# Feed-forward stage of a fused block: transpositions through a float32r view of the normalized tiles

**Profiler page.** One profiled execution on the slowest core, in us unless ns is written; L12 is line 12 of the kernel. 1 busy time (PEld: TensorE's weight loads), 2 busy tenths in 40 slices (PEclk: granted clock), 3 DMA queues, 4 the chain that ended last, 5 costly groups with the idle time before them and its releaser, 6 DMA issues. The chain is left out here.

```text
span 1419.6 us, 32205 instructions
## 1 busy us (share of the span) xinstructions
PE 1344.6 (95%) x9880; PEld 1129.9 (80%) x9880; DVE 1216.5 (86%) x4125; ACT 1001.3 (71%) x2327; POOL 999.5 (70%) x1559
## 2 busy tenths in 40 slices
PE   6999999999999997999799999699999999999994
PEld 3877788877888777999666667599999999999984
DVE  7998899989989884888799998667888888888997
ACT  3888888888888886565467776346677766776773
POOL 4999999999999996444388888334555555655574
PEclk9999999999999999999899999799999999999997
DMA  9999999999999999788699995211222232222213
GB/s 218 229 252 253 254 249 251 258 255 254 243 255 258 257 243 296 269 293 306 169 281 301 300 300 177 94 45 51 84 75 75 75 87 78 75 77 79 84 45 89
DMA packets 357530, 267.48 MB, mean 188 GB/s; under 512 B 60432, under 2 KB 332722, under 8 KB 357362
## 3 DMA queue, kind: packets, MB, share of 16 engines
q1 hardware_dynamic: 355800, 264.76, 70.0%
q10 hardware_dynamic: 1290, 0.46, 0.2%
q0 software_dynamic: 272, 0.21, 0.1%
HBM read 171.02 MB, written 94.37 MB: 187 GB/s over the span
## 5 line engine op out<-in xcount | busy, mean ns | idle before, releaser
L1558 ACT ACTIVATE hT<-psH_d,b 128x512 f32<-128x512 f32 x288 | 197.9, 689 | 154.7 <-PE psH_d L1598 154.6
L675 PE MATMUL psZ_a<-w_all,xT_a 128*128 128x128 f32 x1728 | 229.9, 276 | 0.0
L675 PE MATMUL psZ_a<-w_all,xT_block 128*128 128x384 f32 x576 | 214.0, 495 | 5.2 <-DVE low_ab L744 5.1
L675 PEld LDWEIGHTS psZ_a<-w_all,xT_a 128*128 128x128 f32 x1728 | 209.8, 192 | 2.3 <-ACT xT_a L583 2.1
L599 ACT ACTIVATE sig_a<-psZ_a 128x256 f32<-128x256 f32 (+1 forms) x360 | 153.8, 427 | 79.2 <-PE psZ_a L675 49.5
L611 POOL TENSOR_SCALAR shared<-shared,coefs_early 128x128 f32<-128x128 f32 x468 | 204.7, 460 | 0.0
L662 PE MATMUL psT_a<-ident,shared 128*128 128x128 f32 x1152 | 186.1, 274 | 3.7 <-issue 2.1
L662 PEld LDWEIGHTS psT_a<-ident,shared 128*128 128x128 f32 x1152 | 141.0, 142 | 54.9 <-issue 26.7
L1252 DVE TENSOR_SCALAR shared<-shared,coef 128x128 f32<-128x128 f32 x288 | 179.2, 681 | 1.6 <-POOL xh_b L1632 1.6
L1625 POOL TENSOR_TENSOR u_d<-u_d,gamma 128x512 f32<-128x512 f32 x72 | 94.1, 1307 | 117.4 <-ACT u_d L1541 116.0
L1632 POOL TENSOR_TENSOR xh_b<-shared,b 128x512 f32<-128x512 f32 x72 | 93.5, 1298 | 105.0 <-DVE ffn_sum L1693 103.8
(11 more groups left out here) (234 smaller groups left out, 3165.1 us busy)
## 6 DMA issues: line engine op xcount, KB each, us to landing
shared<-in_x_dram SPq DMA_DIRECT2D x48, 512.0 KB, 5.7
scratch_xT<-xT_block SPq DMA_DIRECT2D x36, 512.0 KB, 5.2
shared<-scratch_xT SPq DMA_DIRECT2D x36, 512.0 KB, 5.0
scratch_x<-x_c SPq DMA_DIRECT2D x36, 512.0 KB, 4.0
shared<-scratch_x SPq DMA_DIRECT2D x36, 512.0 KB, 3.4
shared<-in_x_dram SPq DMA_DIRECT2D x48, 256.0 KB, 5.2
shared<-L_conv_protein_pair_dram SPq DMA_DIRECT2D x24, 512.0 KB, 6.8
shared<-in_L_conv_l_pair_dram SPq DMA_DIRECT2D x24, 512.0 KB, 9.1
```

What stands on the lines that cost most here:

```text
L675: ins = nc.tensor.matmul(out, turned_x(G, i, t0, size)[:, j * P:j * P + P], rhs[i], start=True, stop=True)
L1558: nc.scalar.activation(hT[:, S % 2, f, :], psH[:, f, :], ACT.Gelu, bias=s["b1"][:, f:f + 1]).then_inc(gelued, 1)
```

**Timings so far.**

| what | value |
|---|---|
| time, median of 3 runs | 1424.18 us (1422.3 to 1426.06) |
| span of the profiled execution | 1419.6 us |
| TensorE matmul busy | 1344.6 us, 95% |
| TensorE weight load busy | 1129.9 us, 80% |
| VectorE busy | 1216.5 us, 86% |
| ScalarE busy | 1001.3 us, 71% |
| GpSimd busy | 999.5 us, 70% |

**Computes.**

```python
t = _to_tokens(x)                       # 36864 tokens x 128 channels
n = _ln_t(t)                            # seen by the stage as one batch
rw = routing(mean over tokens of n)     # one pair of experts for all tokens
h = gelu(n @ W1[e] + b1[e])             # for both chosen experts, 2 x 256 hidden
out = sum_e w[e] * (h @ W2[e] + b2[e])
t = t + _layer_norm(out + n, gamma, beta)
```

**Modification.** The identity is also written as a float32r tensor by GpSimd in the setup, and TensorE's first wait is raised by one for it. A second tensor of type float32r is laid at the address of `shared`, and the transpositions of the feed-forward stage read the normalized tiles through it, with the float32r identity and the PSUM bank seen as float32r. VectorE goes on writing the tiles as float32 through the first tensor. The transpositions of the other stages stay float32.

```diff
@@ setup, gpsimd
+        pool.wait_ge(ident_made, 2)
+        nc.gpsimd.tensor_copy(s["ident_turn"][:], s["ident"][:]).then_inc(ident_made, 1)
@@ setup, tensor
-        pe.wait_ge(ident_made, 2)
+        pe.wait_ge(ident_made, 3)
@@
-def ffn_inputs(s):
-
-    shared = s["shared"]
+def ffn_inputs(shared):
+
     X, H, B = 2 * TPB * CH, 8 * CH, TPB * CH
     return (shared[:, X + H:X + H + B].rearrange("p (t c) -> p t c", t=TPB),
             shared[:, X:X + H].rearrange("p (r t c) -> p r t c", r=2, t=4))
@@ feed-forward stage, turn(G)
-                    ins = nc.tensor.transpose(psT[:, G % 2, i * P:i * P + P], xh[:, G % 2, i, :], s["ident"][:])
+                    ins = nc.tensor.transpose(psT[:, G % 2, i * P:i * P + P].bitcast(F32R), s["xh_turned"][:, G % 2, i, :], s["ident_turn"][:])
@@ metaformer_kernel
+        s["ident_turn"] = ctx.enter_context(nc.sbuf_tensor("ident_turn", [P, P], F32R))
...
+        with nc.sbuf_tensor("shared_turned", [P, SPARE + len(PASSES) * TPB * CH], F32R) as shared_turned:
+            s["shared_turned"] = shared_turned
         s["shared"] = ctx.enter_context(nc.sbuf_tensor("shared", [P, SPARE + len(PASSES) * TPB * CH], F32))
-        s["x2"], s["xh_d"] = ffn_inputs(s)
+        s["x2"], s["xh_d"] = ffn_inputs(s["shared"])
+        s["xh_turned"] = ffn_inputs(s["shared_turned"])[1]
```

**Forecast.** The prediction took TensorE to bound the feed-forward stage; from 1424 us, 288 transpositions saving 0.030 us each, 9 us, gave 1415 us, with the identity's copy costing nothing; range 1407 to 1427 us.

**Outcome.** About level: a run takes 0.25% less time than it did.

The changed kernel takes 1420.65 us (median of 19 runs, 1419.18 to 1425.72) against 1423.72 us for the kernel before, measured along with it (19 runs). The ratio is 0.9975, with a 95% interval from 0.9967 to 0.9983: faster by 3.1 us, or 0.25%. That is a third of the 9 us that the prediction took.

The account below looks back on a forecast made before the run.

Parts of the forecast that it names:

- TensorE bounds the stage, and what leaves its queue leaves the time: Feed-forward stage: TensorE is busy in all 50 of 50 us, so whatever leaves its queue in a slot shortens the time.
- it would not take over for 0.12 us less: Feed-forward stage: VectorE, filled for 43.6 of 50 us, does not become the limit when a slot is shorter by 0.12 us.
- Only the last few slots give nothing back: End of the feed-forward stage: only in the last few slots, where TensorE waits, is nothing gained.
- the limit for a transposition is 0.057 us: Feed-forward transpositions: at the wide float32r product's rate each costs 0.057 us; 288 x 0.053 = 15 us saved at most.
- about 0.08 us each, 288 x 0.030 = 9 us: Feed-forward transpositions: weight loads hidden behind only 0.057 us of streaming, so about 0.08 us each, saving 9 us.
- The copy of the identity costs nothing: Setup: the float32r copy of the identity adds no time, as TensorE idles 11.4 us for a load anyway.
- The chip may treat both types alike: Rival, feed-forward transpositions: both types carry all 32 bits, so time stays at 1424 us; chance 0.22 for within 0.3%.
- The way to the slow side, narrow float32r work at twice the cost: Rival, feed-forward transpositions: twice the present 0.110 us each adds 32 us, some 1455 us; chance 0.10 for slower.

**Why the prediction was wrong: the direction held, the size of one transposition and VectorE's part did not.**

The main cause: a slot of the stage raises one group of four tiles, transposes the next and lowers the one before, and the four float32r transpositions of 128 x 128 in it are paced by the loads of the tiles, 0.085 us apart, and not by their streaming, 0.060 us. The last one of each four is paced by the plain load of the lowering product behind it, 0.108 us, as before. That makes 0.07 us a slot, 4.9 us in 70 slots, where 9 us were forecast. VectorE then takes back part of it. Its coefficient chain, 14 small steps that make scale and shift of a block's statistics, holds TensorE up in one slot of six: there the changed kernel takes 6.93 us and the kernel before 6.84, where the other slots fell from 6.77 to 6.70. In 64 slots of the traces 55 others give 3.7 us and 9 such slots take back 0.75, and 3.0 us are left, where the medians are 3.1 us apart. With four steps of the chain left out in both kernels the changed one is ahead by 5.1 us.

- *TensorE bounds the stage, and what leaves its queue leaves the time.* Right for five slots of six, which went from 6.77 to 6.70 us. Wrong for the sixth, where VectorE had already made TensorE wait in the kernel before. The prediction read VectorE's mean, 43.6 of 50 us, and inferred that it would not take over for 0.12 us less; but the 14 chain steps stand in two of six slots, and a mean does not show them. These two slots together take 13.61 us before and 13.63 after.
- *Only the last few slots give nothing back.* Right for them: the four slots before the last add up to 31.04 us before the change and 31.07 after.
- *A float32r product of 512 columns streams at nearly twice the rate, so the limit for a transposition is 0.057 us.* Right: with half of the tile's columns loaded, the transpositions followed one another at 0.061 us with 128 columns streamed. (They also wrote half of the PSUM partitions then, and no run parts the two.)
- *The load is less hidden, so about 0.08 us each, 288 x 0.030 = 9 us.* This is the term that was mis-sized. The cause was the right one, and the 0.08, a guess between 0.057 and 0.110, came close for three of four (0.085, as the loads stand with 128 columns streamed or with 64), but all four were counted alike. The step from the last transposition to the first lowering product is the load of that product, and it stayed at 0.108 us. 3 x 0.024 = 0.07 us a slot, 70 slots: 4.9 us, not 9. The stamps hide this: the transpositions' starts fell by 0.15 us a slot, and the first lowering product, stamped early, waited 0.07 us for its weights.
- *The copy of the identity costs nothing.* Right: with the copy and the second tensor but float32 transpositions the kernel took 1423.93 us, ratio 0.9999.
- *The chip may treat both types alike.* It does not, though the time came nearer to that case than to the forecast: the loads stand 0.085 us apart in float32r where the float32 transpositions stood 0.109 us apart.
- *The way to the slow side, narrow float32r work at twice the cost.* It did not come. But a slow side exists: with each of the four float32r transpositions set between wide products, each was followed by an exposed load of 0.108 us, and the kernel took 1427.57 us, 0.26% more than before the change.

The range, 1407 to 1427 us, held the time, but it was wide enough to hold the unchanged kernel too, and the outcome given the most weight, faster by over 0.3%, did not come: the gain is 0.25%. The changed kernel with the short chain took 1415.16 us, next to the point of 1415; that is chance, as about 2 us of its gain come from one of the last slots, which the shorter chain shortened in the kernel before as well.

The Trainium skill, page "TensorE: Matmul & The Clock Gate", section "Back-to-back issue gap", says that in a stream of load and product pairs both set the spacing, and gives about 81 ns at 128 columns where the streaming alone is about 56. The 0.085 and 0.060 us here come near it. The same page of the Trainium skill, section "LDWEIGHTS (loading the stationary operand)", has the load go by the columns and not by the rows, at P / 1.2 ns, by which 128 columns are estimated at 107 ns. The 108 ns between the loads of the first two lowering products agree; the loads for transpositions are shorter than that, 85 ns in float32r and at most 62 in float32, and here the measurement decides. That halving the columns, not the rows, freed the float32r step agrees too.

**What to carry to other kernels.**

Price a narrow product by the larger of two distances between starts, its own streaming and the load of the product that follows it, and count the last of a group with its successor's load. Look also at the first record behind a changed group: what starts earlier there may only wait longer. Before a saving is multiplied by the number of slots, list the slots' lengths one by one: where one in a few is longer already, another engine ends it, and a mean of busy time won't show that it keeps the saving.

**What the runs showed of the hardware that was not expected.**

- A float32r tile loads slower for a transposition than a float32 tile does: 0.085 us apart against at most 0.062, both with 128 columns of 64 rows and 64 columns streamed, while both records last 0.14 us. Why, no run here tells.
- A turn from products of 128 rows to 64 and back costs 0.27 us with float32r transpositions and 0.30 us with float32 ones. In float32r it is 0.09 us on the way in (0.32 us between starts instead of 0.23), 0.085 us for a first load that is no longer hidden, and 0.09 us on the way back. The turn to 64 loaded columns with 128 rows costs nothing (0.23 us).
- The stamped start of a product can lie before its weights are there: the first lowering product behind float32r transpositions has a record of 0.344 us where the others have 0.275, and the product behind it starts 0.181 us later instead of 0.112.
